# One attention pipe over both batches, with the turn of the probabilities ahead of the scores in each unit

**Trace summary.** How to read it: one execution, slowest core, us unless ns; L and a number is a source line. 1 busy time by engine, 2 the same in 40 slices (tenths; PEclk the granted TensorE clock), 3 DMA queues, 4 the chain that set the end, 5 groups by cost and what they waited for, 6 DMA issues and landing times.

```text
span 1351.9 us, 18180 instructions
## 1 busy us (share of the span) xinstructions
PE 1315.1 (97%) x6075; PEld 1083.0 (80%) x6075; DVE 870.2 (64%) x1174; ACT 682.5 (50%) x943; POOL 398.8 (30%) x338
## 2 busy tenths in 40 slices
PE   6999999999999999999999898999999999999997
PEld 5888888888888888888886676787888888888886
DVE  5644444444485444444445857877999999999994
ACT  3333333333344333333335757752878877877874
POOL 2222222222255222222223626727322222112211
PEclk9999999999999999999999999998999999999999
DMA  7223222222222222222210000323435841466300
GB/s 257 94 104 106 101 93 93 93 93 93 94 94 94 94 102 106 101 93 93 93 63 0 1 1 0 133 87 133 133 100 189 304 150 27 150 217 216 91 9 1
DMA packets 51065, 138.39 MB, mean 102 GB/s; under 512 B 5440, under 2 KB 5952, under 8 KB 51008
## 3 DMA queue, kind: packets, MB, share of 16 engines
q1 hardware_dynamic: 45776, 127.17, 26.1%
q0 software_dynamic: 5232, 10.50, 3.8%
HBM read 223.63 MB, written 10.22 MB: 173 GB/s over the span
## 4 chain that ended last, share of the span: by engine, by line
PE 91%; DVE 5%; ACT 2%; issue 1%; DMA 0%; POOLq 0%; SPq 0%; ACTq 0%
PE bank L1381 28%; PE bank L1383 28%; PE bank L1382 28%; PE bank L1389 4%; DVE activated L1155 1%; DVE probT_lo L1162 1%; PE bank L1541 1%; PE bank L1613 1%; ACT prob L806 1%; PE bank L1542 1%; DVE q_o L1099 0%; ACT probT_hi L800 0%; DVE gu_lo L1082 0%; DMA x_res<-in_x 0%; PE bank L1643 0%
## 5 line engine op out<-in xcount | busy, mean ns | idle before, releaser
L475 POOL TENSOR_TENSOR ctxN_lo<-ctxN_raw,ctxN_hi 128x512 fp32r<-128x512 f32 x128 | 165.3, 1291 | 505.3 <-DVE ctxN_hi L984 505.3
L990 DVE TENSOR_TENSOR hid<-bank,activated 128x512 f32<-128x512 f32 x128 | 88.4, 691 | 277.8 <-ACT activated L683 277.8
L683 ACT ACTIVATE activated<-bank 128x512 f32<-128x512 f32 x128 | 76.6, 598 | 361.3 <-PE bank L1383 361.3
L1381 PE MATMUL bank<-xT_hi,ctxT_lo 128*128 128x512 f32 x512 | 200.5, 392 | 2.1 <-DVE ctxT_lo L977 2.1
L1382 PE MATMUL bank<-xT_lo,ctxT_hi 128*128 128x512 f32 x512 | 199.8, 390 | 0.0
L1383 PE MATMUL bank<-xT_hi,ctxT_hi 128*128 128x512 f32 x512 | 199.7, 390 | 0.0
L1381 PE MATMUL bank<-ctxN_hi,hidT_lo 128*128 128x512 f32 x512 | 199.4, 389 | 0.1
L1383 PE MATMUL bank<-ctxN_hi,hidT_hi 128*128 128x512 f32 x512 | 199.2, 389 | 0.0
L1382 PE MATMUL bank<-ctxN_lo,hidT_hi 128*128 128x512 f32 x512 | 199.2, 389 | 0.0
L1082 DVE TENSOR_TENSOR gu_lo<-raw,gu_hi 128x2048 fp32r<-128x2048 f32 x69 | 156.4, 2292 | 10.1 <-ACT gu_hi L743 4.9
L1381 PE MATMUL bank<-gu_hi,xT_lo 128*128 128x512 f32 x376 | 149.0, 396 | 1.3 <-issue 0.5
(11 more groups left out here) (237 smaller groups left out, 2408.6 us busy)
## 6 DMA issues: line engine op xcount, KB each, us to landing
raw<-in_gate_up SPq DMA_DIRECT2D x69, 1024.0 KB
ctxT_raw<-in_ctx_turned SPq DMA_DIRECT2D x64, 512.0 KB, 3.7
ctxN_raw<-in_ctx_rows SPq DMA_DIRECT2D x64, 512.0 KB, 4.6
wo_raw<-in_gate_up SPq DMA_DIRECT2D x23, 1024.0 KB
xn<-in_down SPq DMA_DIRECT2D x23, 1024.0 KB
x_res<-in_down SPq DMA_DIRECT2D x23, 1024.0 KB
out_x<-x_res SPq DMA_DIRECT2D x8, 256.0 KB, 2.5
xn_rows<-xn SPq DMA_DIRECT2D x8, 256.0 KB, 2.3
```

Of the source, the lines that this page charges most:

```text
L475: nc.gpsimd.tensor_tensor(ctxN_lo[:, k % 2, :], ctxN_raw[:, (k // 2) % 2, k % 2, :], f32(ctxN_hi[:, k % 2, :]), ALU.subtract).then_inc(ctx ...
L683: nc.scalar.activation(activated[:, k % 2, :], X1[k % 2][:, :], ACT.Gelu_apprx_tanh).then_inc(gelu_done, 1)
L990: V.tensor_tensor(hid[:, k % 2, :], X1[k % 2][:, :], activated[:, k % 2, :], ALU.mult).then_inc(hid_done, 1)
L1381: nc.tensor.matmul(out_ap, l_lo, r_hi, start=start and i == 0, stop=False)
```

**Starting point.**

| what | before |
|---|---|
| time, median of 3 runs (lowest to highest) | 1350.6 us (1350.38 to 1354.53) |
| the profiled execution: its time, its span | 1353.64 us, 1351.9 us |
| busy share of the span: PE, DVE, ACT, POOL | 97%, 64%, 50%, 30% |
| mean granted TensorE clock | 0.995 |
| chain that ended last: PE, DVE, ACT, issue | 91%, 5%, 2%, 1% |
| the scores' first matmul (L1541): first and last start | 722.8 and 874.9 us |
| transposes of the probabilities (L1389), matmuls from 716 to 900 us | 256 |

**Reference program.**

```python
x = x + _L0_xattn_ref(_layernorm(x), ctx_1024, ctx_1024, ctx_1024)     # 2 x 512 tokens, 512 wide, context 8192
x = x + _L0_attn_ref(_layernorm(x), Wq, Wkv, Wo, norm_w, norm_b, out_norm_w, out_norm_b)
x = x + _L0_ffn_ref(_layernorm(x), router_w, w_gate, w_up, w_down)     # 8 experts, top 2

def _L0_attn_ref(x, Wq, Wkv, Wo, norm_w, norm_b, out_norm_w, out_norm_b):
    xn = layer_norm(x, norm_w, norm_b)
    q = xn @ Wq                                   # 8 heads of 64
    kv = xn @ Wkv
    k, v = (kv[..., :64], kv[..., 64:])           # one head, shared
    q = q.reshape(b, n, 8, 64).transpose(0, 2, 1, 3) * SCALE
    sim = jnp.einsum('bhid,bjd->bhij', q, k)
    attn = softmax(sim)
    out = jnp.einsum('bhij,bjd->bhid', attn, v)
    out = out.transpose(0, 2, 1, 3).reshape(b, n, 512)
    out = out @ Wo
    return layer_norm(out, out_norm_w, out_norm_b)
```

**Patch.** The two passes over 32 units become one pipe over 64. Within a TensorE step the transposes of unit v - 5 come first, then the scores of unit v, then the values' product. k and v have room for both batches, and the head outputs of batch 0 go to the xT tiles. All side work within the pipe (q, k and v of batch 1, the turns, the output projection of batch 0) uses bank 7. The output projection of batch 0 becomes four tiles, three steps apart; its norm takes the variance from a squared sum instead of the batch statistics. The slots of probabilities go from 5 to 4.

```diff
-    SLOTS = 5
+    SLOTS = 4
-        K_BANK, V_BANK = (bank[0], bank[7]), (bank[1], bank[6])
-        Q_BANK = ((bank[2], bank[4], bank[5], bank[7]), (bank[7], bank[4], bank[5], bank[7]))
-        NORM_BANKS = ((bank[7], bank[7], bank[7], bank[6]), (bank[2], bank[3], bank[4], bank[2]))
-        Y_OF = (bank[2:4] + bank[0:2], (bank[0], bank[1], bank[6], bank[4]))
+        K_BANK, V_BANK = (bank[0], bank[7]), (bank[1], bank[7])
+        Q_BANK = ((bank[2], bank[4], bank[5], bank[7]), (bank[7],) * 4)
+        ASIDE = (bank[7],)
+        Y_OF = ((bank[7],) * 4, (bank[0], bank[1], bank[6], bank[4]))
...
-        PIPE = UNITS + OUT_LAG
+        ALL = B * UNITS
+        PIPE = ALL + OUT_LAG
...
-        ADD_AT, B_STAT_AT, B_SCALE_AT = 0, 4, 10
-        Y_SHIFT_AT, C_STAT_AT, C_NORM_AT = 3, 14, 33
-        X_BIAS_AT = 20
-        TURN_AT, TURN_EVERY = (22, 36), (3, 1)
-        Q_AT = {1: 2, 2: 7, 3: 18}
-        KV_AT = 35
-        RW_AT = 1
+        ADD_AT, B_STAT_AT, B_SCALE_AT, B_TURN_AT = 0, 8, 14, 18
+        Q_AT = ({1: 2, 2: 7, 3: 11}, {0: 28, 1: 33, 2: 36, 3: 39})
+        KV_AT, V_TURN_AT, X_BIAS_AT, RW_AT = 26, 31, 24, 34
+        Y_AT, C_STAT_AT, Z_TURN_AT, C_NORM_AT = 43, 51, 55, 64
...
# TensorE: q of the second batch
-                elif p == 0:
-                    pe.wait_ge(proj_lo_done, LOS + split_to(-1))
-                elif p == PAIRS - 1:
-                    pe.wait_ge(proj_lo_done, LOS + split_to(0))
+                elif p == 1:
+                    pe.wait_ge(v_lo_done, 2)
+                else:
+                    pe.wait_ge(proj_lo_done, LOS + split_to(p - 1))
...
# TensorE: the output projection of the first batch
-            def y_begin():
...
-            def y_end():
...
+            def y_tile(t):
+                pe.wait_ge(proj_lo_done, B * LOS)
+                pe.wait_ge(oT_lo_done, PAIRS)
+                if t >= 1:
+                    pe.wait_ge(y_scaled, t)
+                product(Y_OF[0][t][:, :], [((xT_hi[:, p, tile_cols(t)], xT_lo[:, p, tile_cols(t)]), (wo_hi[:, p, :], wo_lo[:, p, :]))
+                                           for p in range(PAIRS)]).then_inc(y_done, 1)
...
# TensorE: the pipe
+            for v in range(PIPE):
+                if 0 <= v - TURN_LAG < ALL:
+                    w = v - TURN_LAG
+                    pe.wait_ge(prob_done, w + 1)
+                    if w >= 2:
+                        pe.wait_ge(probT_lo_done, w - 1)
+                    turn(TURN[w % 2], prob[:, w % SLOTS, :]).then_inc(prob_turned, 1)
+                if v < ALL:
+                    b, h, i = v // UNITS, v % UNITS // TB, v % TB
...
+                    if v >= 3:
+                        pe.wait_ge(exp_done, v - 2)
+                    q = q_o[:, h // 2, h % 2, tile_cols(i)]
+                    nc.tensor.matmul(SIM[v % 3][:, :], q, kT_lo[b], start=True, stop=False)
+                    nc.tensor.matmul(SIM[v % 3][:, :], q, kT_hi[b], start=False, stop=True).then_inc(sim_done, 1)
+                if v >= OUT_LAG:
...
+                t = tile_at(v, B_TURN_AT, 2)
+                if t is not None:
+                    pe.wait_ge(proj_lo_done, LOS)
+                    if t >= 1:
+                        pe.wait_ge(xT_lo_done["b"], TB + t)
+                    xn_turn("b", TB + t, ASIDE, own=False)
+                t = tile_at(v, Z_TURN_AT, 2)
+                if t is not None:
+                    pe.wait_ge(y_scaled, TB)
+                    z_turn(t, ASIDE)
+                if v == KV_AT:
+                    k_and_v(1)
+                if v == V_TURN_AT:
+                    v_turn(1)
+                for b, p in q_at(v):
+                    q_pair(b, p)
+                t = tile_at(v, Y_AT, 3)
+                if t is not None:
+                    y_tile(t)
...
# VectorE: the pipe (its side work keeps its place behind probT_lo)
+            for v in range(PIPE):
+                if v < ALL:
+                    dve.wait_ge(sim_done, v + 1)
+                    V.tensor_reduce(neg_max[:, v:v + 1], SIM[v % 3][:, :], AX_X, ALU.max, negate=True).then_inc(max_done, 1)
+                if 0 <= v - 1 < ALL:
+                    dve.wait_ge(exp_done, v)
+                    V.reciprocal(row_inv[:, v - 1:v], row_sum[:, v - 1:v]).then_inc(inv_done, 1)
+                if 0 <= v - SPLIT_LAG < ALL:
+                    w = v - SPLIT_LAG
...
+                    V.tensor_tensor(probT_lo[:, h % 2, :, tile_cols(i)], quarters(TURN[w % 2]),
+                                    f32(probT_hi[:, h % 2, :, tile_cols(i)]), ALU.subtract).then_inc(probT_lo_done, 1)
+                b_behind(v)
+                c_behind(v)
```

More of the change, by code:

```diff
@@ L112, in build @@
         rstd = {n: sb(top, f"rstd_{n}", [P, NT]) for n in NORMS}
-        shift = {n: sb(top, f"shift_{n}", [P, TB]) for n in ("y",)}
         wo_sum, wo_mean = sb(top, "wo_sum", [P, KD]), sb(top, "wo_mean", [P, KD])
-        y_var = sb(top, "y_var", [P, TB])
+        y_var = sb(top, "y_var", [P, NT])
         running = sb(top, "running", [P, E, NT], F32R)
@@ L188, in build @@
         q_o = sb(b_, "q_o", [P, PAIRS, 2, S], F32R)
-        kT_hi, kT_lo = split_sb(b_, "kT", [P, S])
+        kT0_hi, kT0_lo = split_sb(b_, "kT0", [P, S])
+        kT1_hi, kT1_lo = split_sb(b_, "kT1", [P, S])
+        kT_hi, kT_lo = (kT0_hi[:], kT1_hi[:]), (kT0_lo[:], kT1_lo[:])
         vT = activated[:, 0, :]
-        vp_hi, vp_lo = split_sb(b_, "vp", [P, TB, 3, DH])
+        vp_hi, vp_lo = split_sb(b_, "vp", [P, B * TB, 3, DH])
         neg_max = activated[:, 1, 0:B * UNITS]
@@ L348, in build, with q_at @@
         ADD_ORDER = (2, 0, 1, 3)
-        def q_at(u):
-            return [p for p in Q_AT if Q_AT[p] == u]
+        def q_at(v):
+            return [(b, p) for b in range(B) for p in Q_AT[b] if Q_AT[b][p] == v]
         def group(n, g):
@@ L356, in group @@
                 return (range(0, TB // 2), range(TB // 2, TB), range(TB, NT))[g]
-            if n in "yc" and g >= 1:
+            if n == "y":
+                return range(g, g + 1)
+            if n == "c" and g >= 1:
                 return range(TB + g - 1, TB + g)
@@ L537, in y_add @@
                 nc.gpsimd.tensor_tensor(x_res[:, t, :], x_res[:, t, :], y_sb[:, t, :], ALU.add).then_inc(self_added, 1)
[L539 to L559, removed]
+            for v in range(ALL):
+                pool.wait_ge(inv_done, v + 1)
+                p = prob[:, v % SLOTS, :]
+                nc.gpsimd.tensor_tensor(p, p, row_inv[:, v:v + 1].broadcast_to([P, S]), ALU.mult).then_inc(prob_done, 1)
+                if v == B_STAT_AT + TB:
+                    power("b", 1)
+                t = tile_at(v, B_SCALE_AT + 2, 1)
+                if t is not None:
+                    b_bias(t)
+                t = tile_at(v, X_BIAS_AT, 2)
+                if t is not None:
+                    x_bias(TB + t)
+                t = tile_at(v, Y_AT + 3, 3)
+                if t is not None:
+                    power("y", t)
+                t = tile_at(v, Y_AT + 6, 3)
+                if t is not None:
+                    y_add(t)
+            power("c", 0)
             def rows_of(index, dst, table):
@@ L771, in q_hi, with y_scale, y_square @@
                                          scale=SCALE).then_inc(proj_hi_done, 1)
[L773 to L783, removed]
+            def y_scale(t):
+                act.wait_ge(norm_rstd["y"], t + 1)
+                act.wait_ge(y_scaled, t + 1)
+                nc.scalar.activation(y_sb[:, t, :], y_sb[:, t, :], ACT.Copy, scale=rstd["y"][:, t:t + 1]).then_inc(y_weighted, 1)
+            def y_square(t):
+                act.wait_ge(y_done, t + 1)
+                if t >= 1:
+                    act.wait_ge(y_squared, t)
+                nc.scalar.activation(y_sb[:, t, :] if t < TB else hid[:, 0, :], Y_OF[t // TB][t % TB][:, :], ACT.Square,
+                                     scale=float(D) ** -0.5, accum_out=y_var[:, t:t + 1]).then_inc(y_squared, 1)
             k_hi(0)
@@ L787, in _ @@
             v_hi(0)
[L788 to L833, removed]
@@ new lines, in _ @@
+            for v in range(PIPE):
+                if 0 <= v - SPLIT_LAG < ALL:
+                    w = v - SPLIT_LAG
+                    i, h = w % TB, w // TB
+                    act.wait_ge(prob_turned, w + 1)
+                    if h >= 2:
+                        act.wait_ge(pv_done, h - 1)
+                    nc.scalar.activation(probT_hi[:, h % 2, :, tile_cols(i)], quarters(TURN[w % 2]),
+                                         ACT.Copy).then_inc(probT_hi_done, 1)
+                if v < ALL:
+                    act.wait_ge(max_done, v + 1)
+                    if v >= SLOTS:
+                        act.wait_ge(prob_turned, v - SLOTS + 1)
+                    nc.scalar.activation(prob[:, v % SLOTS, :], SIM[v % 3][:, :], ACT.Exp,
+                                         bias=neg_max[:, v:v + 1], accum_out=row_sum[:, v:v + 1]).then_inc(exp_done, 1)
+                t = tile_at(v, B_SCALE_AT + 1, 1)
```

(211 more changed lines are left out.)

118 lines of the change are left out of this document (15 added, 103 removed).

**Forecast.** The prediction took TensorE at full clock to bound attention, VectorE in its first 40 us. A gain of 14 us and a loss of 15 us gave about +1 us: 1352 us, 8 times in 10 between 1342 and 1361.

**After the run.** The edit cost 3.1% of the run time.

The changed kernel takes 1394.17 us (median of 4 runs, 1391.52 to 1395.84), the kernel before 1352.21 us in the same session (4 runs, 1350.38 to 1354.53). The ratio is 1.0308, with a 95% interval from 1.0281 to 1.0334: slower by 42 us. The range of the prediction ended at 1361 us.

What follows compares the result with a forecast made beforehand.

Steps and rivals of the forecast that it cites:

- What bounds attention: Attention, about 167 of 1351.9 us: TensorE limits it at full clock, VectorE in the first 40 us.
- The hand-over at the side jobs: End of TensorE's unit in attention: about 1.0 us lost at each of some 15 side jobs, 15 us.
- The gain: Attention: drain and refill between batches removed, scores off a tight loop; some 14 of 25.4 us given back.
- The clock: Attention: TensorE taken at full clock; no time put down for a lower clock.
- The way to the other side: Side jobs in attention: only a third of waits real, 5 us; 1342 us; faster by over 0.3% given 0.29.

**Why the prediction was wrong.**

**The main cause.** In the one pipe all side work of the second batch and of the output projection goes through one bank. Each side job at the end of a TensorE step waits until VectorE has split the one before. VectorE does that at the end of its own step, behind probT_lo, which depends on the transposes at the start of the very step that waits. TensorE stands still at 18 side jobs, 40.9 us in all; VectorE ends 17 of these waits, 35.8 us or 2.1 us each, and the last, 5.1 us, is for a normed tile from GpSimd. With nothing changed but VectorE's side splits moved ahead of probT_lo, the kernel took 1365.0 us in place of 1394.2, against 1352.6 before: 70% of the loss came back. That a second bank for the side work would do the same is not shown; none was given to it.

**What bounds attention: right.** The prediction said that a plain step runs at TensorE's own rate of 1.6 us, and that VectorE sets the pace at first. Both stayed so in the changed kernel: transposes 1.6 us apart between side jobs, VectorE 9.78 of 10 us busy at its most loaded. That everything behind attention follows its end was right too: attention ended 40.3 us later, the kernel 42 us.

**The hand-over at the side jobs: rightly seen, but sized far too small, and this is the step that failed.** The prediction put about 1.0 us at each of some 15 side jobs, 15 us. It was 2.3 us at each of 18, 40.9 us. The hand-over was built up from transposes, probT_hi, probT_lo and the side split, 2.6 us, out of the chain of the kernel before. (The prediction gave the last three of these pieces as 1.98 us; from 775.43 to 777.37 us they take 1.94, which changes little.) In the changed kernel the hand-over takes 3.9 us in the mean of the 17 side jobs whose wait VectorE ends, and 3.96 in the chain at the second output tile. There ScalarE still had an exponential (0.77 us) and its own half of the side job (0.58 us) to do ahead of probT_hi. It was late with them because its split of the step before had waited for the values' product (start, us, engine, line, operation, tiles, and in brackets the wait; L1356 is the product's last matmul):

```profile
859.33 0.60 ACT L783 ACTIVATE probT_hi<-bank 128x512 fp32r<-128x512 f32 x1 [1.55 <-PE bank L1356]
```

The buffer of probT holds two heads, and the product that frees it now runs at the end of the step, behind the transposes. At the third output tile probT_hi waits for the product of its own step and starts 1.69 us behind the start of its transposes (chain of waits: start, us, engine, tile, line):

```profile
869.39 0.44 PE bank L1362 x4
...
870.75 0.25 PE bank L1356
871.08 0.61 ACT probT_hi L783
...
873.21 0.47 PE bank L1354
```

In attention ScalarE waits 34.1 us in this way. So the new order has its hand in the loss: the prediction took the hand-over from a kernel in which the product stood ahead of the transposes. With the transposes put back behind the product in the one pipe the hand-over takes 3.1 us in the mean, 0.8 us less. But then 0.6 us of TensorE's own work covers it in place of 1.8, and the kernel took 1401.2 us, still longer.

**The gain: too large.** The prediction gave back 14 us, out of 25.4 us that scores waited for the exponential. That 25.4 counts two rows of one wait: 10.5 us ahead of the matmuls and 14.9 us ahead of their weight loads. These are the rows of the kernel before, the weight loads first (busy us, mean ns of one, then idle us before and what ended it), then the matmuls (us, times, longest):

```profile
L1541 PEld LDWEIGHTS bank<-kT_lo,q_o 128*128 128x128 f32 x64 | 12.1, 189 | 19.3 <-ACT prob L806 14.9 <-issue 1.9 <-DVE x_res L1113 1.4
```

```profile
PE bank L1541 <- ACT prob L806: 10.5, 20, 1.4
```

Only 10.5 us were TensorE's to win, and in the changed kernel 4.2 us came back as waits of the transposes for probT_lo. With the order alone changed in the two passes the kernel took 1348.55 us, 0.25% less than before. So the order by itself is a small gain, and the one pipe with its side work on one bank brings the loss. The gain from removing the drain and refill between the batches was not measured by itself.

**The clock: left out.** The prediction took full clock throughout. In seven of ten stretches of 20 us the granted clock lay under 1.00 in the changed kernel, in one of ten in the kernel before. With the waits filled by idle matmuls the clock stayed full in nine of ten and the kernel took 1384.5 us, so about 9 us of the loss are the clock.

Together: TensorE's waits in attention grew from 15.8 to 47.2 us, 31.4 us, and with 9 us for the clock that is 40.4 us. The end of attention moved by 40.3 us.

**The way to the other side: wrong.** The prediction's rival was that only a third of the side waits, 5 us, would be real. They came to 40.9 us, nearly three times the 15 us of the forecast itself.

**Still open.** With the side splits ahead the kernel is 12.4 us above the kernel before. TensorE's waits are 26.5 us there, against 15.8, which answers for most of it. Which of them another placement would save was not tried. An earlier norm of the second batch, on top of that, moved the time by 2 us, within the intervals.

**What to carry to other kernels.**

When side work shares one buffer in a software pipe, write down the whole chain from one use to the next, through each engine's queue in order, and compare it with the length of a step. If it is longer, place the releasing instruction ahead of the step's own dependent work, or lay the side jobs a step further apart; a semaphore that is safe can still close a loop within one step. Of these only the first was tried here. A wait that shows both ahead of a matmul and ahead of its weight load is one wait, to be counted once.

**What was not expected of the hardware.**

The clock fell after waits that are short beside the whole. The changed kernel's timeline behind its longest wait, 5.09 us (start, us, engine, line, operation, tiles):

```profile
764.97 1.09 PE L1362 MATMUL bank<-ident,xn 128*128 128x128 f32 x4 [5.09 <-POOL xn L525]
...
767.57 0.63 PE L1354 MATMUL bank<-probT_hi,vp_lo 128*128 128x512 f32 x1
767.99 0.63 PE L1355 MATMUL bank<-probT_lo,vp_hi 128*128 128x512 f32 x1
```

Behind the wait the matmuls start 0.42 us apart, which is the lower level of 1.2 GHz. The granted clock had fallen in the wait itself, to 0.50 in the stretch from 763 to 764 us, and it was full again from 770 us on. Behind a wait of 2.60 us it was otherwise:

```profile
789.13 0.50 PE L1354 MATMUL bank<-xT_hi,wkv_lo 128*128 128x512 f32 x1 [2.60 <-DVE xT_lo L921]
...
789.71 0.39 PE L1356 MATMUL bank<-xT_hi,wkv_hi 128*128 128x512 f32 x1
789.93 0.40 PE L1354 MATMUL bank<-xT_hi,wkv_lo 128*128 128x512 f32 x1
...
791.34 0.63 PE L1355 MATMUL bank<-xT_lo,wkv_hi 128*128 128x512 f32 x1
791.76 0.63 PE L1356 MATMUL bank<-xT_hi,wkv_hi 128*128 128x512 f32 x1
```

The burst starts at the upper level of 2.4 GHz, 0.22 us apart, and about 1.2 us later the matmuls are 0.42 us apart. Seven times from 760 to 920 us the clock fell to the lower level, each time in or just behind a wait of 2.0 to 5.1 us. But behind other waits as long, such as 2.66 us up to 812.26 us and 2.57 us up to 839.80 us, it stayed full, so the length of a single wait doesn't tell it here.

The Trainium skill (TensorE: Matmul & The Clock Gate, HAM oscillation — how this bites in real kernels) describes a kernel that waits for loads between short bursts: the clock drops in the wait, and the next burst starts at half rate. The trace agrees for the wait of 5.09 us, a wait for GpSimd in place of a load; behind the six shorter ones, waits for VectorE, the clock fell only when the burst had already begun, by up to 1.2 us. Matmuls with no use, 28.6 us of them, made the kernel 10 us shorter.
